# A gated time-mix and expert kernel on one core: the pad fill moved ahead of Wo, the expert loop's row addresses moved two tiles ahead, the last stage's shared products regrouped, and half of its row loads moved to ScalarE's queue

## The chip, the core and the metric

The kernel runs on 1 core of one Trainium2 chip. The metric is device time in microseconds. In the rows PE is TensorE, DVE is VectorE, ACT is ScalarE, POOL is GpSimd and SP is SyncE, which here only issues DMAs.

## What is computed

The input x has 4 batches of 1024 tokens with 256 features: 4096 tokens, or 32 tiles of 128 tokens, or 8 groups of 4 tiles. Cut to what matters:

```
xn = layernorm(x)
# time mix
xt = layernorm(xn) * ln_w + ln_b ; x_prev = xt shifted by one token
K, V, R = mixes of xt and x_prev, times Wk, Wv, Wr ; R = sigmoid(R)
S[t] = S[t-1] * decay + K[t]
s = xn + (R * (S * first + K) * V) @ Wo.T
# experts
scores = sigmoid(xn @ router.T) ; two of eight experts per token (grouped top-k), weights w1, w2
routed = w1 * expert_a(xn) + w2 * expert_b(xn),  expert(x) = (silu(x @ gate) * (x @ up)) @ down
shared = (silu(xn @ sw_gate) * (xn @ sw_up)) @ sw_down
out = x + s * silu(routed + shared)
```

## The kernel before, in words

The work has four stages. **First** (to about 65 us of the profiled span) x is loaded, normalised, sent through the shared expert's gate and up products (the result h_all stays in SBUF) and through the router. SP issues all loads in one order: x in eight chunks, the expert weights, wa (Wr, Wv and Wk), then a wait for the fifth expert's low part, `experts_lo_set`, the load of wo (L321), and then the fill of `sorted_rows` in DRAM with pad rows (L325, 9,159 KB), which waits for wa to have landed.

**Second** comes the time mix, group by group: z and its transposes on PE (L1186), the projections (L1221), the scan on DVE (L993), Wo's product (L1128 to L1130, L1235). Beside it POOL scatters each token's row twice to its places in `sorted_rows` (L454), eight scatters a group. It starts when the fill has landed (`pads_out`) and the places are known (`places_set`, L787 and L790 on DVE). Among the scatters POOL adds the time mix's result to the rows, `add_y` (L441): group 0's after two groups of scatters, group 1's after three; groups 2 to 5 are added by DVE (L1010), groups 6 and 7 by POOL again. `copy_y` on ACT (L616) copies Wo's product out of its bank into y_new and waits until `add_y` of the group before has read y_new, and PE waits for that copy.

**Third** is the expert loop over 71 sorted tiles, three steps deep: in step s PE transposes tile s (L1339), multiplies tile s-1 by gate and up, turns tile s-2 (L1358) and multiplies tile s-3 by down. DVE computes each tile's target rows, dest (L1066), and POOL scatters the finished tile to `expert_rows` (L466). `xring` and `dest` are rings of eight.

**Last** the rows of each token's two experts are loaded back, 1,024 KB for each group (L359; group 0 in four pieces), into six slots. Per tile PE adds h_all times shared_down ("shared part", L1385) and the first expert's row times a diagonal of weights ("first part", L1389) in PSUM. DVE adds the second expert's row (`gate_sum`, L1080), ACT applies silu (L709), DVE multiplies by s (`gate_product`, L1089), POOL adds x (L479), SP stores. DVE's order is written out: sum 0, product 0, sum 1, sum 2, product 1, sum 3, product 2, and so on to sum 6, product 5. Each sum waits for all four first parts of its group (`first_done`). Group 0 has four PSUM banks and later groups two each, in rotation, so that PE starts group g from 3 on when product g-4 has been taken (`gated_set`, L1413; group 3 when product 0 has).

A matmul of the last stage is two instructions in the trace, so four tiles' parts are eight. Before the first rows are there, PE issues the eight shared parts of group 0 and of half the tiles of groups 1 and 2, twice over; the first pass is overwritten by the second.

Of the kernel before, what the change touches and what calls it, by code (L numbers as in the profile page):

```python
# [35 lines left out]
ds = bass.ds  # L36
# [75 lines left out]
def gated_time_mix_kernel(nc, x, vectors, bias, router, wo, wr_wv_wk, expert_w, out):  # L112
# [6 lines left out]
    with ExitStack() as ctx:  # L119
# [177 lines left out]
        def group_banks(g):  # L297

            if g == 0:
                return bank[:, 0:GT, 0:C]  # L300
            at_ = 2 * ((g + 1) % 4)
            return bank[:, at_:at_ + 2, :].rearrange("p b (t c) -> p (b t) c", c=C)
# [6 lines left out]
        def _(sp):  # L309
# [5 lines left out]
            for e in range(0, EXPERTS, 4):  # L315
                sp.dma_start(stage[:, e:e + 4], expert_w[:, e:e + 4]).then_inc(experts_in[e // 4], 16)
            sp.dma_start(wa[:], wr_wv_wk).then_inc(wa_in, 16)


            sp.wait_ge(experts_lo_set, 5)  # L320
            sp.dma_start(wo_f, wo).then_inc(attn_in, 16)  # L321

            sp.wait_ge(pad_set, 3)
            sp.wait_ge(wa_in, 16)
            sp.dma_start(sorted_rows.rearrange("(i p) c -> p i c", p=P),  # L325
                         pad_row[:].unsqueeze(1).to_broadcast([P, SORTED_TILES, ROW])).then_inc(pads_out, 16)


# [34 lines left out]
            for t in range(GT):  # L363
                load_y(0, t, 1, y_first[t])
            for g in range(1, GROUPS):
                if g >= Y_SLOTS:
                    sp.wait_ge(first_done, g - Y_SLOTS + 1)
                    sp.wait_ge(sum_set, g - Y_SLOTS + 1)
                load_y(g, 0, GT, y_in[g % Y_SLOTS])
# [114 lines left out]
        def _(act):  # L484
# [219 lines left out]


            def gate_silu(part, tiles, g):
                act.wait_ge(sum_set, part + 1)
                there = group_banks(g)[:, tiles]
                nc.scalar.activation(there, there, ACT.Silu).then_inc(silu_y_set, 1)  # L709

            for g in range(GROUPS - 1):
                gate_silu(g, slice(0, GT), g)
            gate_silu(GROUPS - 1, slice(0, 2), GROUPS - 1)
            gate_silu(GROUPS, slice(2, GT), GROUPS - 1)

# [100 lines left out]
        def _(dve):  # L816
# [221 lines left out]
            def step(s):  # L1038
                u = s

                def has(d):
                    return 0 <= s - d < SORTED_TILES
# [5 lines left out]
                if has(1):  # L1048
                    dve.wait_ge(e_silu_set, s)
                    if has(3):  # L1050
                        dve.wait_ge(e_ht_done, s - 2)
                    nc.vector.tensor_tensor(h_t[:, (u - 1) % 2, :], bank[:, 2 + (u - 1) % 2, INNER:2 * INNER],  # L1052
                                            silu_t[:, (u - 1) % 2, :], ALU.mult).then_inc(e_h_set, 1)
                if has(2):
                    dve.wait_ge(e_hhi_set, s - 1)
                    nc.vector.tensor_tensor(mid_lo[:, u % 2, 0:INNER], bank[:, 4 + u % 2, 0:INNER],  # L1056
                                            f32(mid_hi[:, u % 2, 0:INNER]), ALU.subtract).then_inc(e_hlo_set, 1)
                if has(3):
                    slot = (u - 3) % XRING

                    dve.wait_ge(xring_in[slot], 2 * (s - 3 - slot) + 16)
                    if has(3 + XRING):

                        dve.wait_ge(yring_out[slot], 2 * (s - 3 - slot))

                    nc.vector.scalar_tensor_tensor(dest[:, slot:slot + 1], xring[:, slot, C + 1:C + 2],  # L1066
                                                   my_place[:, ds(s - 3, 1)], xring[:, slot, C:C + 1],
                                                   ALU.is_equal, ALU.add).then_inc(dest_set, 1)
                if has(3) and (u - 3) % 2 == 1:
# [53 lines left out]
        def _(pe):  # L1123
# [258 lines left out]

            def shared_part(g, t, alone=False):
                tile = g * GT + t
                nc.tensor.matmul(sum_of(g, t), h_all[:, tile * P:(tile + 1) * P], shared_down[:], start=True, stop=alone)  # L1385

            def first_part(g, t):
                y_landed(g, t)
                mm = nc.tensor.matmul(sum_of(g, t), diagonals[:, g * GT + t, :],  # L1389
                                      y_slots[g % 2][:, g // 2 % (Y_SLOTS // 2), t, 0:C], start=False, stop=True)  # L1390
                if t == GT - 1 or g == GROUPS - 1 and t % 2 == 1:
# [5 lines left out]
            pe.wait_ge(diagonal_set, TILES)  # L1397
            for turn in range(2):
                if turn == 0:
                    pe.wait_ge(e_lo_set, SORTED_TILES)  # L1400
                    pe.wait_ge(e_h_set, SORTED_TILES)
                for t in range(GT):
                    shared_part(0, t, turn == 0)
                if turn == 0:
                    pe.wait_ge(e_hlo_set, SORTED_TILES)
                    for b in range(2):
                        pe.wait_ge(e_y_set[b], (SORTED_TILES + 1 - b) // 2)
                for g in (1, 2):
                    for t in (0, 2):
                        shared_part(g, t, turn == 0)  # L1410
            for g in range(GROUPS):
                if g >= 3:
                    pe.wait_ge(gated_set, max(1, g - 3))  # L1413
                for t in range(GT):
                    if g >= 3 or g >= 1 and t % 2 == 1:
                        shared_part(g, t)
                    first_part(g, t)


# [32 lines left out]
```

## Time and profile before

| what | us |
|---|---|
| median of 3 runs | 362.42 (361.4 to 362.68) |
| profiled execution, its own time | 361.68 |
| its span | 359.9 |
| PE busy | 312.0 (87%) |
| DVE busy | 272.6 (76%) |
| ACT busy | 207.0 (57%) |
| POOL busy | 183.7 (51%) |
| expert loop on PE, first to last matmul | 195.3 to 308.0 |
| that is, for 74 steps | 112.7 |
| last stage on PE | 308.0 to 346.8 |

The profiled execution's time is 1.78 us more than its span and 0.74 us under the median. Times in the rows are us from the span's start. Lines L... are those of the listing above. The share of PE is high throughout, so what counts is where PE stands still and where its clock falls.

### The profile page before, as it was taken

What the parts mean: (1) busy time and instruction counts of PE and PEld (TensorE: products, weight loads), DVE (VectorE), ACT (ScalarE), POOL (GpSimd) and SP (SyncE); (2) the same over time, 40 slices, a digit from 0 to 9 for tenths busy, and PEclk for the clock granted to TensorE, in tenths of its full rate; (3) what the DMA queues carried; (4) which work ended last, traced back from release to release, by engine and by line L of the source; (5) the groups of instructions that cost most, each with busy time, mean ns of one, the idle gap of its engine ahead of it and who ended that gap; (6) DMA issues with size and microseconds to landing.
All of it is one profiled execution on the core that took longest, in us unless ns stands there. A gap on an engine that the chain in (4) does not pass through costs nothing.

```text
span 359.9 us, 6436 instructions
## 1 busy us (share of the span) xinstructions
PE 312.0 (87%) x1679; PEld 234.4 (65%) x1679; DVE 272.6 (76%) x725; ACT 207.0 (57%) x503; POOL 183.7 (51%) x194
## 2 busy tenths in 40 slices
PE   5597988875999399999998999999999999959950
PEld 5375666333645255555654899999999999728840
DVE  3887787999979369999997387888777877126890
ACT  3697787929562664674622677777777776112230
POOL 3214163000377887777762266666666666402670
PEclk9699899996999799999999999999999999979995
DMA  7970003999422222222224067777776675299953
GB/s 247 379 323 0 3 0 84 305 314 270 136 86 88 74 88 101 92 103 95 98 88 117 3 165 233 212 219 211 222 250 194 205 219 187 65 326 386 360 179 117
DMA packets 44097, 61.60 MB, mean 171 GB/s; under 512 B 4637, under 2 KB 35232, under 8 KB 43808
## 3 DMA queue, kind: packets, MB, share of 16 engines
q1 hardware_dynamic: 37152, 44.32, 40.7%
q0 software_dynamic: 6480, 16.85, 12.8%
q8 instruction: 16, 0.26, 0.3%
q14 instruction: 17, 0.14, 0.1%
q10 hardware_dynamic: 432, 0.02, 0.1%
HBM read 30.76 MB, written 31.33 MB: 173 GB/s over the span
## 4 chain that ended last, share of the span: by engine, by line
PE 56%; DMA 14%; DVE 8%; POOL 8%; ACT 6%; issue 5%; SPq 1%; ACTq 0%; POOLq 0%; DVEq 0%
PE bank L1221 11%; DMA sorted_rows<-pad_row 10%; PE bank L1128 9%; PE bank L1130 8%; PE bank L1129 8%; POOL sorted_rows L454 5%; PE bank L1339 5%; PE bank L1389 3%; ACT rows L497 3%; PE bank L1385 3%; PE bank L1358 2%; DMA wx_lo<-expert_rows 2%; PE bank L1140 2%; PE bank L1186 1%; DMA rows<-x 1%
## 5 line engine op out<-in xcount | busy, mean ns | idle before, releaser
L454 POOL DMA_INDIRECT sorted_rows<-rows,place x64 | 68.9, 1077 | 56.3 <-DMA sorted_rows<-pad_row 37.4
L466 POOL DMA_INDIRECT expert_rows<-scratch,dest x71 | 69.9, 985 | 37.8 <-issue 21.4
L1221 PE MATMUL bank<-scratch,wa 128*128 128x512 f32 x96 | 46.7, 632 | 3.0 <-DVE scratch L950 2.0
L1128 PE MATMUL bank<-wx_hi,in_hi 128*128 x142 | 46.2, 326 | 0.3 <-DVE in_lo L1046 0.3
L1046 DVE TENSOR_TENSOR in_lo<-bank,in_hi 128x256 fp32r<-128x256 f32 x71 | 30.0, 423 | 13.3 <-ACT in_hi L683 11.9
L1130 PE MATMUL bank<-wx_hi,in_lo 128*128 x142 | 40.0, 282 | 0.0
L1129 PE MATMUL bank<-wx_lo,in_hi 128*128 x142 | 39.9, 281 | 0.0
L1221 PEld LDWEIGHTS bank<-scratch,wa 128*128 128x128 f32 x96 | 18.7, 205 | 23.7 <-issue 21.2
L688 ACT ACTIVATE scratch<-bank 128x128 f32<-128x128 f32 x71 | 19.7, 278 | 23.8 <-PE bank L1130 23.8
L1221 PE MATMUL bank<-xring,wa 128*128 128x512 f32 x64 | 29.7, 596 | 1.9 <-ACT scratch L609 1.2
L1052 DVE TENSOR_TENSOR scratch<-bank,scratch 128x128 f32<-128x128 f32 x71 | 20.7, 292 | 13.0 <-ACT scratch L688 6.8
L683 ACT CAST in_hi<-bank 128x256 fp32r<-128x256 f32 x71 | 26.7, 376 | 6.8 <-PE bank L1339 6.5
L1339 PE MATMUL bank<-ident,xring 128*128 128x128 f32 x142 | 27.5, 276 | 0.8 <-issue 0.2
L1128 PEld LDWEIGHTS bank<-wx_hi,in_hi 128*128 128x128 f32 x142 | 26.7, 188 | 1.9 <-issue 1.0
L709 ACT ACTIVATE bank<-bank 128x1024 f32<-128x1024 f32 (+1 forms) x9 | 8.2, 913 | 32.7 <-DVE bank L1080 32.7
L1129 PEld LDWEIGHTS bank<-wx_lo,in_hi 128*128 128x128 f32 x142 | 26.9, 190 | 0.0
L1130 PEld LDWEIGHTS bank<-wx_hi,in_lo 128*128 128x128 f32 x142 | 26.7, 188 | 0.0
L1128 PE MATMUL bank<-wx_hi,mid_hi 128*128 x71 | 26.0, 366 | 0.2 <-DVE mid_lo L1056 0.2
L404 POOL TENSOR_TENSOR rstd<-tmp_a,rstd 128x4 f32<-128x4 f32 x8 | 8.7, 1093 | 33.2 <-DVE tmp_a L855 33.2
L479 POOL TENSOR_TENSOR scratch<-scratch,rows 128x1024 f32<-128x1024 f32 x5 | 10.9, 2175 | 22.6 <-DVE rows L1089 22.6
L1385 PE MATMUL bank<-shared_down,h_all 128*128 128x256 f32 x80 | 21.8, 386 | 0.0
L1221 PEld LDWEIGHTS bank<-xring,wa 128*128 128x128 f32 x64 | 11.6, 190 | 14.7 <-issue 13.6
(197 smaller groups left out, 859.8 us busy)
## 6 DMA issues: line engine op xcount, KB each, us to landing
sorted_rows<-pad_row SPq DMA_DIRECT2D x1, 9159.0 KB, 34.5
xring<-sorted_rows SPq DMA_DIRECT2D x71, 129.0 KB, 2.6
rows<-x SPq DMA_DIRECT2D x8, 512.0 KB, 7.9
wx_lo<-expert_rows SPq DMA_DIRECT2D x4, 1024.0 KB, 11.7
scratch<-expert_w SPq DMA_DIRECT2D x2, 1536.0 KB, 12.0
wx_hi<-expert_rows SPq DMA_DIRECT2D x3, 1024.0 KB, 14.5
scratch<-x SPq DMA_DIRECT2D x5, 512.0 KB
out<-scratch SPq DMA_DIRECT2D x5, 512.0 KB, 5.7
```

What stands on the lines that cost most here:

```text
L454: nc.gpsimd.indirect_dma_start(sorted_rows, bass.IndirectOffsetOnAxis(ap=place[:, t:t + 1], axis=0), rows[:, t, :], None).then_inc(scatter ...
L466: nc.gpsimd.indirect_dma_start(expert_rows, bass.IndirectOffsetOnAxis(ap=dest[:, r:r + 1], axis=0), yring[:, r % YRING, :], None, bounds_c ...
L683: nc.scalar.copy(in_hi[:, u % 2, 0:C], bank[:, u % 2, 0:C]).then_inc(e_hi_set, 1)
L688: nc.scalar.activation(silu_t[:, (u - 1) % 2, :], bank[:, 2 + (u - 1) % 2, 0:INNER], ACT.Silu).then_inc(e_silu_set, 1)
L1046: nc.vector.tensor_tensor(in_lo[:, u % 2, 0:C], bank[:, u % 2, 0:C], f32(in_hi[:, u % 2, 0:C]), ALU.subtract).then_inc(e_lo_set, 1)
L1052: nc.vector.tensor_tensor(h_t[:, (u - 1) % 2, :], bank[:, 2 + (u - 1) % 2, INNER:2 * INNER], silu_t[:, (u - 1) % 2, :], ALU.mult).then_inc ...
L1128: nc.tensor.matmul(out_ap, hi_l, hi_r, start=first_, stop=False)
L1129: nc.tensor.matmul(out_ap, hi_l, lo_r, start=False, stop=False)
L1130: return nc.tensor.matmul(out_ap, lo_l, hi_r, start=False, stop=last_)
L1221: mm = nc.tensor.matmul(bank[:, bank_no, :], wa[:, w, k, d * P:(d + 1) * P], mixed[:, k * GROUP:(k + 1) * GROUP], start=k == 0, stop=k == ...
L1339: mm = nc.tensor.transpose(bank[:, u % 2, k * P:(k + 1) * P], xring[:, slot, k * P:(k + 1) * P], ident[:])
L1385: nc.tensor.matmul(sum_of(g, t), h_all[:, tile * P:(tile + 1) * P], shared_down[:], start=True, stop=alone)
```

## The change

Four edits.

1. SP issues the pad fill directly behind wa and waits for `experts_lo_set` and loads wo after it.
2. In the expert loop DVE computes dest for tile s-1, between h_t and mid_lo, and no longer for tile s-3 behind mid_lo. The wait for the slot's earlier scatter, `yring_out`, moves with it: from the scatter of tile s-11 to that of tile s-9.
3. In the last stage every group has two banks, 2(g mod 4) and the next. PE issues the shared parts of groups 0 to 3, all four tiles each, before the first rows are there, once. Behind the first parts of group g, from 1 to 4, it waits for `gated_set` g, which is product g-1, and issues the shared parts of group g+3. Both tiles of a bank form one accumulation.
4. ACT issues the loads of groups 1, 3 and 5, after the last piece of group 0 has landed, and that of group 7 behind its silu of group 1. SP keeps groups 0, 2, 4 and 6.

```
         def group_banks(g):
-            if g == 0:
-                return bank[:, 0:GT, 0:C]
-            at_ = 2 * ((g + 1) % 4)
+            at_ = 2 * (g % 4)
...
-            sp.wait_ge(experts_lo_set, 5)
-            sp.dma_start(wo_f, wo).then_inc(attn_in, 16)
             sp.wait_ge(pad_set, 3)
             sp.wait_ge(wa_in, 16)
             sp.dma_start(sorted_rows...pad_row...).then_inc(pads_out, 16)
+            sp.wait_ge(experts_lo_set, 5)
+            sp.dma_start(wo_f, wo).then_inc(attn_in, 16)
...
-            for g in range(1, GROUPS):
+            for g in range(2, GROUPS, 2):
                 if g >= Y_SLOTS:
                     sp.wait_ge(first_done, g - Y_SLOTS + 1)
                     sp.wait_ge(sum_set, g - Y_SLOTS + 1)
...
+            for n in range(YRING):
+                act.wait_ge(yring_out[n], 16 * ((SORTED_TILES - n + YRING - 1) // YRING))
+            act.wait_ge(e_down_done, SORTED_TILES)
+            act.wait_ge(y_first[GT - 1], 16)
+            for g in range(1, Y_SLOTS, 2):
+                load_y(g)
...
             for g in range(GROUPS - 1):
                 gate_silu(g, slice(0, GT), g)
+                if g == 1:
+                    act.wait_ge(first_done, g + 1)
+                    load_y(g + Y_SLOTS)
...
+            pe.wait_ge(e_lo_set, SORTED_TILES)
+            shared_parts(0)
+            pe.wait_ge(e_h_set, SORTED_TILES)
+            shared_parts(1)
+            pe.wait_ge(e_hlo_set, SORTED_TILES)
+            shared_parts(2)
+            for b in range(2):
+                pe.wait_ge(e_y_set[b], (SORTED_TILES + 1 - b) // 2)
+            shared_parts(3)
             for g in range(GROUPS):
-                if g >= 3:
-                    pe.wait_ge(gated_set, max(1, g - 3))
                 for t in range(GT):
-                    if g >= 3 or g >= 1 and t % 2 == 1:
-                        shared_part(g, t)
                     first_part(g, t)
+                if g >= 1 and g + 3 < GROUPS:
+                    pe.wait_ge(gated_set, g)
+                    shared_parts(g + 3)
```

In the rows of order below, L numbers of the changed kernel are its own: L1395 is the shared part, L1400 the first part, L319 the pad fill, L323 the load of wo.

SP's queue at the end of the first stage, before:

```order
L317 DMA wa<-wr_wv_wk 128x1536
L321 DMA scratch<-wo 128x512 [waits experts_lo_set]
L325 DMA sorted_rows<-pad_row 128x71x258 [waits wa_in,pad_set]
L336 DMA xring<-sorted_rows 128x258 [waits scattered5,scattered4,scattered6,scattered3,scattered7,scattered2,r_done,scattered1,scattered0]
L336 DMA xring<-sorted_rows 128x258 x3
```

and after:

```order
L315 DMA wa<-wr_wv_wk 128x1536
L319 DMA sorted_rows<-pad_row 128x71x258 [waits wa_in,pad_set]
L323 DMA scratch<-wo 128x512 [waits experts_lo_set]
L333 DMA xring<-sorted_rows 128x258 [waits scattered5,scattered4,scattered6,scattered3,scattered7,scattered2,r_done,scattered1,scattered0]
L333 DMA xring<-sorted_rows 128x258 x3
```

The fill no longer stands behind the wait for `experts_lo_set`; the load of wo now stands behind the fill.

PE in the last stage, from the rows of group 2 (y_in2) to those of group 3 (y_in3), before:

```order
L1389 MATMUL bank<-wx_hi,diagonals 128x256 [waits y_in2]
L1385 MATMUL bank<-shared_down,h_all 128x256
L1389 MATMUL bank<-wx_hi,diagonals 128x256 x2
L1385 MATMUL bank<-shared_down,h_all 128x256
L1389 MATMUL bank<-wx_hi,diagonals 128x256
L1385 MATMUL bank<-shared_down,h_all 128x256 [waits gated_set]
L1389 MATMUL bank<-wx_lo,diagonals 128x256 [waits y_in3]
```

and after:

```order
L1400 MATMUL bank<-wx_hi,diagonals 128x256 [waits y_in2]
L1400 MATMUL bank<-wx_hi,diagonals 128x256 x3
L1395 MATMUL bank<-shared_down,h_all 128x256 [waits gated_set]
L1395 MATMUL bank<-shared_down,h_all 128x256 x3
L1400 MATMUL bank<-wx_lo,diagonals 128x256 [waits y_in3]
L1400 MATMUL bank<-wx_lo,diagonals 128x256 x3
L1395 MATMUL bank<-shared_down,h_all 128x256 [waits gated_set]
```

Both have a wait for `gated_set` between groups 2 and 3, but its count differs: 1 (product 0) before, 2 (product 1) after. The next one asks for 1 before and 3 after.

## Rows read from the trace of the kernel before

**Rows 1.** Chain that ended last, in order of time: start, us, what.

```profile
59.74 34.52 DMA sorted_rows<-pad_row
...
314.56 7.96 DMA wx_lo<-expert_rows
```

**Rows 2.** SP: what its queue waited for; and issues with KB, us to landing.

```profile
SPq L321 <- DVE wx_lo L866: 47.2, 1, 47.2
...
xring<-sorted_rows SPq DMA_DIRECT2D x71, 129.0 KB, 2.6
...
wa<-wr_wv_wk SPq DMA_DIRECT2D x1, 768.0 KB, 14.9
```

**Rows 3.** Timeline of SP, start of span: start, us, line, operation.

```profile
11.62 0.43 SPq L317 DMA_DIRECT2D wa<-wr_wv_wk  x1
```

**Rows 4.** Timeline of POOL; in brackets idle time before, and releaser.

```profile
94.56 1.24 POOL L454 DMA_INDIRECT sorted_rows<-rows,place  x1 [37.38 <-DMA sorted_rows<-pad_row]
...
117.71 2.19 POOL L441 TENSOR_TENSOR rows<-scratch,rows 128x1024 f32<-128x1024 f32 x1
```

**Rows 5.** Timeline of DVE, where the places are complete.

```profile
80.75 0.19 DVE L790 TENSOR_SCALAR rows<-my_place 128x32 f32<-128x32 f32 x1
```

**Rows 6.** Timeline of ACT: the first reader of wo; copy_y, group 1.

```profile
69.05 0.61 ACT L659 CAST wo_hi<-scratch 128x512 fp32r<-128x512 f32 x1
...
119.98 0.58 ACT L616 COPY scratch<-bank 128x512 f32<-128x512 f32 x1 [9.43 <-POOL rows L441]
```

**Rows 7.** Timeline of PE, time mix: last projection of group 2, then z transposes.

```profile
112.83 3.60 PE L1221 MATMUL bank<-xring,wa 128*128 128x512 f32 x8
122.81 1.97 PE L1186 MATMUL bank<-ident,diagonals 128*128 128x128 f32 x8 [6.39 <-ACT scratch L616]
...
139.27 1.04 PE L1186 MATMUL bank<-ident,diagonals 128*128 128x128 f32 x8
...
153.91 1.04 PE L1186 MATMUL bank<-ident,diagonals 128*128 128x128 f32 x8
```

**Rows 8.** Expert loop, DVE and PE timelines: mid_lo of tile 67, its down product.

```profile
303.57 0.28 DVE L1056 TENSOR_TENSOR mid_lo<-bank,mid_hi 128x128 fp32r<-128x128 f32 x1
303.77 0.21 DVE L1066 SCALAR_TENSOR_TENSOR dest<-xring,my_place 128x1 uint32<-128x1 f32 x1
...
304.29 0.36 PE L1128 MATMUL bank<-wx_hi,mid_hi 128*128 x1
```

**Rows 9.** Timeline of PE, last stage.

```profile
307.99 7.07 PE L1385 MATMUL bank<-shared_down,h_all 128*128 128x256 f32 x32
...
318.56 2.24 PE L1389 MATMUL bank<-wx_hi,diagonals 128*128 128x256 f32 x4 [1.69 <-DMA wx_hi<-expert_rows]
322.57 1.22 PE L1389 MATMUL bank<-wx_lo,diagonals 128*128 128x256 f32 x2 [1.77 <-DMA wx_lo<-expert_rows]
...
325.90 0.59 PE L1385 MATMUL bank<-shared_down,h_all 128*128 128x256 f32 x2
```

**Rows 10.** Timeline of DVE, last stage: sums (L1080) and products (L1089).

```profile
329.55 1.66 DVE L1080 SCALAR_TENSOR_TENSOR bank<-wx_hi,weight,bank 128x256 f32<-128x256 f32 x4 [0.93 <-PE bank L1389]
331.13 1.22 DVE L1089 TENSOR_TENSOR rows<-bank,rows 128x1024 f32<-128x1024 f32 x1
333.01 1.66 DVE L1080 SCALAR_TENSOR_TENSOR bank<-wx_lo,weight,bank 128x256 f32<-128x256 f32 x4 [0.66 <-PE bank L1389]
...
343.37 1.67 DVE L1080 SCALAR_TENSOR_TENSOR bank<-wx_hi,weight,bank 128x256 f32<-128x256 f32 x4 [0.66 <-PE bank L1389]
```

**Rows 11.** Stretches of 1 us, PE: stretch, us, busy (instructions), clock, DMA share, GB/s.

```profile
121.00:122.00 1.00, 0.00 (x0) 0.50 0.40 140
...
127.00:128.00 1.00, 1.00 (x3) 0.67 0.38 132
```

**Rows 12.** The same view, last stage.

```profile
319.00:320.00 1.00, 0.99 (x3) 0.50 1.02 379
...
325.00:326.00 1.00, 1.00 (x5) 0.68 1.05 387
```

More of the change, by code:

```diff
@@ L703, in _, with load_y @@
             run_steps(step, after)
+            def load_y(g):
+                act.dma_start(y_slots[g % 2][:, g // 2 % (Y_SLOTS // 2), :],
+                              expert_tiles[:, g * GT:(g + 1) * GT, :]).then_inc(y_in[g % Y_SLOTS], 16)
+            for n in range(YRING):
[4 more added lines that the diff above has]
+                load_y(g)
             def gate_silu(part, tiles, g):
@@ L1053, in step @@
                                             silu_t[:, (u - 1) % 2, :], ALU.mult).then_inc(e_h_set, 1)
+                    slot = (u - 1) % XRING
+                    dve.wait_ge(xring_in[slot], 2 * (s - 1 - slot) + 16)
+                    if has(1 + XRING):
+                        dve.wait_ge(yring_out[slot], 2 * (s - 1 - slot))
+                    nc.vector.scalar_tensor_tensor(dest[:, slot:slot + 1], xring[:, slot, C + 1:C + 2],
+                                                   my_place[:, ds(s - 1, 1)], xring[:, slot, C:C + 1],
+                                                   ALU.is_equal, ALU.add).then_inc(dest_set, 1)
                 if has(2):
@@ L1057, in step @@
                                             f32(mid_hi[:, u % 2, 0:INNER]), ALU.subtract).then_inc(e_hlo_set, 1)
[L1058 to L1068, printed above, removed]
                 if has(3) and (u - 3) % 2 == 1:
@@ L1381, in y_landed, with shared_parts @@
                     pe.wait_ge(y_in[g % Y_SLOTS], 16 if g % Y_SLOTS == 0 else 16 * (g // Y_SLOTS + 1))
-            def shared_part(g, t, alone=False):
-                tile = g * GT + t
-                nc.tensor.matmul(sum_of(g, t), h_all[:, tile * P:(tile + 1) * P], shared_down[:], start=True, stop=alone)
+            def shared_parts(g):
+                for t in range(GT):
+                    tile = g * GT + t
+                    nc.tensor.matmul(sum_of(g, t), h_all[:, tile * P:(tile + 1) * P], shared_down[:],
+                                     start=t % 2 == 0, stop=False)
             def first_part(g, t):
@@ L1389, in first_part @@
                 mm = nc.tensor.matmul(sum_of(g, t), diagonals[:, g * GT + t, :],
-                                      y_slots[g % 2][:, g // 2 % (Y_SLOTS // 2), t, 0:C], start=False, stop=True)
+                                      y_slots[g % 2][:, g // 2 % (Y_SLOTS // 2), t, 0:C], start=False, stop=t % 2 == 1)
                 if t == GT - 1 or g == GROUPS - 1 and t % 2 == 1:
@@ L1397, in _ @@
             pe.wait_ge(diagonal_set, TILES)
[L1398 to L1401, printed above, removed]
-                for t in range(GT):
[L1403 to L1411, printed above, removed]
-                if g >= 3:
-                    pe.wait_ge(gated_set, max(1, g - 3))
-                for t in range(GT):
-                    if g >= 3 or g >= 1 and t % 2 == 1:
-                        shared_part(g, t)
+            pe.wait_ge(e_lo_set, SORTED_TILES)
[7 more added lines that the diff above has]
+            shared_parts(3)
+            for g in range(GROUPS):
+                for t in range(GT):
                     first_part(g, t)
+                if g >= 1 and g + 3 < GROUPS:
+                    pe.wait_ge(gated_set, g)
+                    shared_parts(g + 3)
 def kernel(**inputs):
```

## The prediction, made blind

> **What bounds the kernel now.** I read the chain of waits first, then the timelines of the engines at its two places that are not PE, then the clock over short stretches. Outside these places the chain runs through PE, which the change leaves alone.
>
> The first place is the pad fill. It runs on the chain for 34.52 us [rows 1] because its queue stood 47.2 us before the load of wo [rows 2]. POOL's first scatter waits 37.38 us for it and starts at 94.56 [rows 4]. The places the scatters need are complete at 80.75 + 0.19 = 80.94 [rows 5]. Sixteen scatters and 23.15 us later POOL adds group 0, at 117.71 [rows 4]; ACT's copy waits 9.43 us for that [rows 6], and PE waits 6.39 us for the copy [rows 7].
>
> The second place is the last stage. PE spends 7.07 us on shared parts that cover the wait for rows, waits for group 0's rows at 318.56 and for group 1's at 322.57 [rows 9], and from then on it works through. DVE's sums then follow PE at a pace of 333.01 - 329.55 = 3.46 us a group and wait 0.66 us each time for PE [rows 10]. So from 322.6 on the stage is PE's: sixteen instructions a group at 7.07 / 32 = 0.221 us [rows 9].
>
> **The change, part by part.**
>
> *Pad fill first.* The new start is wa's landing: issued at 11.62 [rows 3], 14.9 us to landing [rows 2], so 26.5. With 34.5 us [rows 1] it lands at 61.0, long before 80.94. POOL's first scatter then starts at about 81.2, some 13.4 us sooner. Its 16 scatters end and the addition starts at 104.3 and ends at 106.5. ACT reached the copy at 119.98 - 9.43 = 110.55 [rows 6], so nothing is left of its wait, nor of PE's 6.39 us. There is more: PE's clock is at half in the gap (0.50 at 121) and comes back within 127 to 128 [rows 11]. The turn after the gap takes 139.27 - 122.81 = 16.46 us and the next one 153.91 - 139.27 = 14.64 [rows 7], 1.82 us less for the same work. The sum is 6.39 + 1.82 = 8.2 us, and I take it whole: PE's projection before the gap ended at 116.4 [rows 7], and the next late thing, the copy of group 1's second half, is then bounded by PE's own product, no longer by POOL. The bounds are 6.4 us, if the clock falls anyway, and 8.6. Later scatters run 13 us ahead of a time mix that moves only 8 us, so they cannot become late. wo is issued just before 59.7 as now [rows 1] and, 256 KB behind a fill that landed at 61.0, is there by about 63; ACT first reads it at 69.05 [rows 6], and the 6 us between hide it. Without them it would cost what it is late by.
>
> *dest two tiles sooner.* The number of instructions is the same. dest takes at most 0.21 us of DVE and now precedes mid_lo. mid_lo of tile 67 ends at 303.57 + 0.28 = 303.85 and PE takes it at 304.29 [rows 8]: 0.44 us of room for 0.21. Queued behind the moved wait for `yring_out` are mid_lo, the copy of y and the next tile's in_lo, and PE waits for all of these. The wait asks for a scatter issued about five steps earlier, 7.6 us at 112.7 / 74 = 1.52 us a step; the nearest landing in the rows is 2.6 us for as many bytes [rows 2], so it is met. The other end, DVE waiting there, has no row. POOL is not released sooner at the end of the loop, because it also needs the copy of y. I take 0, with -0.2 to +0.5.
>
> *Shared parts of four groups ahead.* The cover is unchanged: 32 instructions before, 32 after. Behind the first rows PE has 8 shared parts, 16 instructions, fewer: 3.5 us of its work is gone. But what it waits for changes. The wait for `gated_set` behind group g's first parts asks for product g-1, and DVE's written order puts product g-1 behind sum g, which waits for group g's first parts. So for g = 2, 3 and 4 PE must stand through a sum and a product, and DVE must then stand through PE's shared parts and first parts. Queued behind PE's wait are the first parts of group g+1, which the next sum waits for. For g = 1 it asks for product 0, which DVE runs ahead of sum 1; that is met.
>
> One such turn costs: sum to product 331.13 - 329.55 = 1.58, product 1.22 [rows 10], together 2.80; eight shared and eight first instructions, 16 x 0.221 = 3.54 [rows 9]; two handovers of about 0.05. That is 6.45 us against the 3.46 of now. PE stands 2.9 us in each turn. A stand of 1.69 us was enough for the half clock at 318.56 [rows 9, 12], and after the stand before 322.57 eight instructions took 325.90 - 322.57 = 3.33 us [rows 9] where eight at full clock take 1.77; the clock was back within 325 to 326 [rows 12]. So I add 1.6 us a turn: 8.05 us. The bounds are 6.45 (the clock holds) and 6.45 + 3.54 = 10.0 (it stays at half).
>
> *Odd groups from ACT's queue.* ACT waits for group 0's last piece, which is there when PE takes it, by 318.56 [rows 9], and its first load is issued 0.43 us later [rows 3], at 319.0. SP's queue then holds groups 2 and 4. Group 1 was next in line and landed at 314.56 + 7.96 = 322.5 [rows 1]. The engines are full from 319 on, at 379 GB/s [rows 12], so 1.05 MB takes 2.8 us alone and 5.5 us at half share. A small load takes 2.6 us to land, 0.3 of it data (129 KB) [rows 2], so 2.3 us are fixed. Alone, group 1 lands at 319.0 + 2.3 + 2.8 = 324.1; at half share at 326.8; as the last of three behind group 0's landing, at 318.5 + 3 x 2.8 = 326.9, the same. I take 326.8, 4.3 us later than now, since groups 2 and 4 are both queued. The landing of the other odd groups (group 3 a shared 5.5 us behind) is hidden by the turns. ACT's three issues, 0.43 us each, end well before PE has group 1.
>
> The Trainium skill, page "DMA: Bandwidth & Descriptors", section "Issuing engines are not separate DMA queues", says that DMAs started from different engines run on the same 16 DMA engines and interleave, and that starting them from several engines saves only the sequencer's time. By that rule group 1 lands at the shared time and not at the time alone. No row here has both queues busy, so this trace does not show it.
>
> **The sum.** Group 1's first parts start at 326.8; 3.33 us at half clock, then group 4's shared and group 2's first parts, 3.54 us: sum 2 starts at 333.7. Three turns of 8.05 bring sum 5 to 357.8. From there no wait for a bank is left, and DVE is the slower one: 2.80 to sum 6, at 360.6. It starts at 343.37 now [rows 10], and what follows it keeps its length. The last stage loses 17.2 us. With the 8.2 us of the time mix the span is 359.9 - 8.2 + 17.2 = 368.9 and the time, 1.78 us above the span, 370.7. The median before is 0.74 us over the profiled execution, so I expect the median of after between 370 and 371.5.
>
> **The rivals.**
>
> *The clock holds and group 1 lands alone.* Three turns of 6.45 save 4.8 us, and 324.1 for 326.8 another 2.7: the last stage loses 9.7 us, the time is 363.2, and about 366 with one of the two. For it: the stands are short, 2.9 us. Against it: after 1.69 us the clock was at half [rows 12]. Chance 0.17.
>
> *The wait for the bank costs nothing (the other side).* If product g-1 is ready when PE asks for it, the removed shared parts count and DVE bounds the stage at 2.80 a group: sum 6 at 329.55 + 4 x 2.80 = 340.75, 2.6 us sooner, or 1.7 us later if group 1 is late by 4.3. The time is 361.7 - 8.2 - 2.6 = 350.9, or 355.2. It decides where a turn costs less than 3.46 + 8.2 / 3 = 6.2 us. Against it stands the order of DVE's sums and products, in which product g-1 never comes before sum g. Chance 0.07, which also covers a gain of the first part larger than I see.
>
> *The fill's gain does not come.* Another wait holds PE at 116.4, or the fill is slowed among the first stage's loads. Then the full loss shows: 370.7 + 8.2 = 378.9. Against it: wa is the last load in front of the fill, and nothing but wo follows [rows 2, 3]. Chance 0.05.
>
> *The clock stays at half through the turns.* 3 x (10.0 - 8.05) = 5.8 us more: 376.5. Chance 0.08.
>
> **How the numbers follow.** My forecast has 0.63. The range takes the forecast with both neighbours of the clock's and the landing's bounds but not their joint lower end: 364.5 to 376.5. About 0.5% (1.8 us) is what a measurement of this kernel can tell from no change. Faster by more than that has 0.07, within it 0.06 (the lowest part of the first rival), slower 0.87.
>
> **What would show each step.** Right: the fill starts near 26.5 and the first scatter near 81; no wait of PE above 1 us between 116 and 123; the expert loop starts about 8 us sooner and takes the same 112.7 us; in the last stage three idle stretches of PE of about 2.9 us released by DVE's product, three of DVE of 3.6 us and more released by the first parts, and a granted clock that falls in them. Wrong: PE's waits there under 1 us, sums 3.5 us or less apart, or a first-group landing before 324 on the scale of before. Wrong in the first part: PE still waits in the copy's place, or DVE waits at dest in the loop.

## The result and the profile after

| | before | after |
|---|---|---|
| median of 4 runs each, side by side | 362.55 us | 374.33 us |
| profiled execution: time, span, mean granted clock | 361.68, 359.9, 0.943 | 374.08, 372.3, 0.935 |
| first shared part of the last stage starts | 307.99 | 301.09 |
| from there to sum 6 | 35.38 us | 54.69 us |

The changed kernel is slower: the ratio of its time to the kernel before is 1.032, with a 95% interval of 1.028 to 1.037. The prediction was 370.7, so the time came out 3.6 us above it and inside its range. The last two lines of the table hold the whole change of the span: 6.9 us come back before the last stage and 19.3 are lost in it, 12.4 together.

**The time mix.** The timeline of SP after (start, us, line, operation) shows wa, the fill and wo:

```profile
12.29 0.43 SPq L315 DMA_DIRECT2D wa<-wr_wv_wk  x1
26.61 0.38 SPq L319 DMA_DIRECT2D sorted_rows<-pad_row  x1
59.12 0.33 SPq L323 DMA_DIRECT2D scratch<-wo  x1
```

and the timeline of POOL after, the first scatter and the addition of group 0, as in [rows 4] (idle time before and releaser in brackets):

```profile
81.58 1.24 POOL L451 DMA_INDIRECT sorted_rows<-rows,place  x1 [24.57 <-issue]
...
102.24 2.20 POOL L438 TENSOR_TENSOR rows<-scratch,rows 128x1024 f32<-128x1024 f32 x1
```

The fill starts 33 us sooner, and the scatters are now released by their places, not by the fill. PE after, the same stretch as [rows 7]:

```profile
86.48 7.95 PE L1229 MATMUL bank<-scratch,wa 128*128 128x512 f32 x12 [2.62 <-DVE scratch L962]
...
102.88 1.04 PE L1194 MATMUL bank<-ident,diagonals 128*128 128x128 f32 x8
...
111.86 1.95 PE L1229 MATMUL bank<-xring,wa 128*128 128x512 f32 x4 [1.37 <-ACT scratch L606]
...
118.51 1.04 PE L1194 MATMUL bank<-ident,diagonals 128*128 128x128 f32 x8
...
132.53 1.04 PE L1194 MATMUL bank<-ident,diagonals 128*128 128x128 f32 x8
...
146.78 1.04 PE L1194 MATMUL bank<-ident,diagonals 128*128 128x128 f32 x8
```

The 6.39 us in front of the transposes are gone. The turns that took 20.56 (from 102.25 to 122.81), 16.46 and 14.64 us before take 15.63, 14.02 and 14.25 here. In between stands a new wait of 1.37 us, for ACT's sigmoid. The trace shows where it comes from. The same DVE product and the same sigmoid, before:

```profile
101.52 0.69 DVE L979 TENSOR_TENSOR scratch<-scratch 128x512 f32<-128x512 f32 x1
...
108.74 0.58 ACT L609 ACTIVATE scratch<-bank 128x512 f32<-128x512 f32 x1
```

and after:

```profile
102.15 2.84 DVE L991 TENSOR_TENSOR scratch<-scratch 128x512 f32<-128x512 f32 x1
...
111.14 0.58 ACT L606 ACTIVATE scratch<-bank 128x512 f32<-128x512 f32 x1
```

POOL's addition of group 0, moved forward by 15 us, now runs from 102.24 to 104.44, beside this product. The product takes 2.84 us for 0.69 and ends 0.55 us behind the addition. ACT copies the product before it comes to the sigmoid, and the sigmoid starts 2.4 us later than before. It is so in all nine traces with the fill moved: the product beside the addition takes 2.57 to 2.90 us. In the five others nothing of DVE runs beside this addition, and the product takes 0.69. No run moved the addition alone.

**The last stage.** The chain of waits after, its end (start, us, what), against the tail of [rows 1]:

```profile
312.42 9.83 DMA wx_lo<-expert_rows
322.29 3.78 PE bank L1400 x8
326.07 2.32 PE bank L1395 x8
328.39 1.74 PE bank L1400 x8
330.16 1.66 DVE bank L1088 x4
331.82 1.14 DVE rows L1097
333.00 2.87 PE bank L1395 x8
335.87 2.55 PE bank L1400 x8
338.45 1.66 DVE bank L1088 x4
340.11 1.14 DVE rows L1097
341.29 3.42 PE bank L1395 x8
344.71 1.74 PE bank L1400 x8
346.47 1.66 DVE bank L1088 x4
348.14 1.14 DVE rows L1097
349.32 1.99 PE bank L1395 x8
351.31 1.74 PE bank L1400 x8
353.08 1.66 DVE bank L1088 x4
```

Read it downwards. Group 1's rows take 9.83 us from issue to landing. Then, three times over, a sum, a product, eight instructions of shared parts and eight of first parts follow each other, each waiting for the one above: nothing overlaps. The waits table of the stage after (total, times, longest) names the two causes:

```profile
PE bank L1400 <- DMA wx_lo<-expert_rows: 9.2, 1, 9.2
PE bank L1395 <- DVE rows L1097: 8.6, 3, 2.9
```

The three turns last 8.29, 8.02 and 6.61 us. They differ by PE's granted clock alone: DVE's part is the same in each, and from the first shared part to the next sum, sixteen PE instructions, it is 5.45, 5.18 and 3.76 us. The stretches of 6 us after, PE (stretch, us, busy, clock, DMA share, GB/s):

```profile
332.00:338.00 6.00, 5.00 (x15) 0.72 0.36 125
338.00:344.00 6.00, 3.12 (x8) 0.73 0.00 0
344.00:350.00 6.00, 3.12 (x14) 0.98 0.26 87
```

From sum 5 on DVE is the slower one, 2.70 us to sum 6 where it was 3.46.

### The profile page after: what moved, and what is told of

Read it like the earlier page. It is cut to its first block, busy times and chain, and to the rows that moved or that the text cites. A ratio compares the mean times of both kernels' runs of the same rounds, so it can differ in the third digit from the quotient of the medians.

```text
span 372.3 us, 6407 instructions
## 1 busy us (share of the span) xinstructions
PE 309.0 (83%) x1663; PEld 231.5 (62%) x1663; DVE 274.7 (74%) x725; ACT 206.9 (56%) x503; POOL 182.7 (49%) x194
## 4 chain that ended last, share of the span: by engine, by line
PE 64%; DVE 15%; DMA 6%; ACT 5%; issue 5%; POOL 1%; SPq 1%; ACTq 0%; DVEq 0%; POOLq 0%
PE bank L1229 18%; PE bank L1136 9%; PE bank L1138 8%; PE bank L1137 8%; PE bank L1347 5%; PE bank L1400 3%; PE bank L1395 3%; ACT rows L494 3%; DMA wx_lo<-expert_rows 3%; DVE bank L1088 3%; PE bank L1148 2%; PE bank L1366 2%; PE bank L1243 2%; DVE rows L1097 2%; DMA rows<-x 2%
## 5 line engine op out<-in xcount | busy, mean ns | idle before, releaser
L451 POOL DMA_INDIRECT sorted_rows<-rows,place x64 | 67.8, 1059 | 43.5 <-issue 43.3
L1058 DVE TENSOR_TENSOR in_lo<-bank,in_hi 128x256 fp32r<-128x256 f32 x71 | 29.9, 422 | 12.9 <-ACT in_hi L680 12.4
L1395 PE MATMUL bank<-shared_down,h_all 128*128 128x256 f32 x64 | 17.9, 438 | 8.6 <-DVE rows L1097 8.6
L600 ACT CAST mid_hi<-scratch 128x512 fp32r<-128x512 f32 x12 | 7.4, 619 | 25.3 <-DVE scratch L991 25.3
```

Source lines behind the costliest of these rows:

```text
L451: nc.gpsimd.indirect_dma_start(sorted_rows, bass.IndirectOffsetOnAxis(ap=place[:, t:t + 1], axis=0), rows[:, t, :], None).then_inc(scatter ...
L1058: nc.vector.tensor_tensor(in_lo[:, u % 2, 0:C], bank[:, u % 2, 0:C], f32(in_hi[:, u % 2, 0:C]), ALU.subtract).then_inc(e_lo_set, 1)
```

## The experiments

Every kernel was compared with the kernel before in the same rounds. "Group 1" is when PE starts group 1's first parts, and "length" when sum 6 starts, both counted in the profiled execution from the first shared part of the last stage; "turns" are the steps from sum 2 to 5. The ratios are to the kernel before.

| kernel | time, us | ratio | 95% interval | group 1 | turns | length |
|---|---|---|---|---|---|---|
| before | 362.55 | | | 14.58 | 3 x 3.45 | 35.38 |
| after | 374.33 | 1.0322 | 1.0277 to 1.0368 | 21.20 | 8.29, 8.02, 6.61 | 54.69 |
| e1 fill first, alone | 355.74 | 0.9764 | 0.9729 to 0.9799 | 14.83 | 3 x 3.45 | 37.04 |
| e2 places, alone | 363.69 | 0.9992 | 0.9972 to 1.0012 | 14.35 | 3 x 3.46 | 35.61 |
| e3 shared parts, alone | 375.5 | 1.0293 | 1.0243 to 1.0343 | 14.73 | 8.29, 8.09, 6.60 | 48.39 |
| e4 ScalarE's queue, alone | 370.65 | 1.0179 | 1.0138 to 1.0219 | 20.42 | 3 x 3.45 | 42.26 |
| e5 shared parts one group later | 361.09 | 0.9917 | 0.9889 to 0.9944 | 20.96 | 3 x 3.46 | 41.07 |
| e6 ScalarE does not wait | 371.86 | 1.0195 | 1.0137 to 1.0254 | 15.98 | 8.29, 9.58, 8.22 | 52.91 |
| e7 group 4 held back | 370.55 | 1.0187 | 1.0135 to 1.0240 | 18.07 | 6.60, 6.60, 6.61 | 49.11 |
| e8 best version | 353.9 | 0.9730 | 0.9702 to 0.9758 | 14.25 | 3 x 3.45 | 34.29 |
| e9 all but the fill | 380.26 | 1.0498 | 1.0456 to 1.0539 | 21.62 | 6.60, 6.61, 6.60 | 52.67 |
| e10 changed kernel again | 373.77 | 1.0306 | 1.0275 to 1.0337 | 20.82 | 8.29, 8.16, 6.60 | 54.67 |
| e11 as e1, again | 356.27 | 0.9819 | 0.9792 to 0.9847 | 14.42 | 3 x 3.45 | 36.43 |
| e12 as e8, again | 354.8 | 0.9778 | 0.9754 to 0.9802 | 14.71 | 3 x 3.45 | 35.26 |

The kernel before had 364.05 us beside e1 to e4, 363.99 beside e5 to e8 and 362.28 beside e9 to e12.

### One part at a time

**e1**, the kernel before with the fill moved:

```
-            sp.wait_ge(experts_lo_set, 5)
-            sp.dma_start(wo_f, wo).then_inc(attn_in, 16)
             sp.wait_ge(pad_set, 3)
...
+            sp.wait_ge(experts_lo_set, 5)
+            sp.dma_start(wo_f, wo).then_inc(attn_in, 16)
```

> The kernel before with the first edit alone: the pad fill ahead of the wait and the load of wo. Theory A (each edit acts where the prediction put it): the traces of before and after put the first transposes of the expert loop at 195.3 and 188.1, 7.2 us apart, and the rest of the kernel is as before, so 362.5 - 7.2 = 355.3, between 354.3 and 356.3; PE's wait of 6.4 us for the copy on ScalarE is gone. Theory B (the gain of 7.2 us comes from another edit, the places in the expert loop for instance): 362 to 363. Theory C (the fill's gain is given back in the last stage, which then starts on other timing): 358 to 362.

Measured: 355.74 us, ratio 0.976. Its last stage starts at 301.08, as in the changed kernel, so all of the earlier start comes from this edit. The new wait for ACT's sigmoid comes with it, in the timeline of PE of e1:

```profile
111.05 1.95 PE L1221 MATMUL bank<-xring,wa 128*128 128x512 f32 x4 [1.49 <-ACT scratch L609]
```

**e2**, dest two tiles sooner:

```
+                    slot = (u - 1) % XRING
...
+                                                   my_place[:, ds(s - 1, 1)], xring[:, slot, C:C + 1],
...
-                    slot = (u - 3) % XRING
...
-                                                   my_place[:, ds(s - 3, 1)], xring[:, slot, C:C + 1],
```

> The kernel before with the second edit alone: dest computed two tiles sooner. Theory A: nothing waits for it, 362.5 within 0.5 us, and the expert loop lasts 112.7 us as before. Theory B (the moved wait for the scatter holds VectorE and with it the loop): the loop is longer by 1 us or more, 363.5 to 366. Theory C (GpSimd's scatters finish sooner): 361.0 to 362.0, with the last scatter starting up to 1.3 us sooner behind the last matmul of the loop.

Measured: ratio 0.999, interval 0.997 to 1.001. The edit has no effect that this comparison can tell.

**e3**, the shared parts of four groups ahead, with all rows on SP's queue:

```
-            at_ = 2 * ((g + 1) % 4)
+            at_ = 2 * (g % 4)
...
+                if g >= 1 and g + 3 < GROUPS:
+                    pe.wait_ge(gated_set, g)
+                    shared_parts(g + 3)
```

> The kernel before with the third edit alone: shared parts of four groups ahead, two banks a group; all rows of the last stage still come by SyncE's queue. Theory A (the loss is mainly the three serial turns of TensorE and VectorE): group 1 lands where it did, sums 2 to 5 are 22 to 24 us apart in all where they were 10.4, and sum 5 to sum 6 is 2.7 for 3.5: 362.5 + 12.6 - 0.8 = 374.3, between 373 and 376. Theory B (the loss is from ScalarE's queue, and TensorE's wait for a bank is hidden while rows arrive): sums 3.5 us apart or less and a time of 359 to 363. Theory C (the turns exist but the clock holds when group 1 is not late): sums 6.5 us apart, 370 to 372.

Measured: ratio 1.029. Group 1 is in its place, and the turns are there in full. PE in the last stage of e3:

```profile
324.12 3.78 PE L1390 MATMUL bank<-wx_lo,diagonals 128*128 128x256 f32 x8 [2.20 <-DMA wx_lo<-expert_rows]
...
334.94 2.76 PE L1385 MATMUL bank<-shared_down,h_all 128*128 128x256 f32 x8 [2.88 <-DVE rows L1087]
...
343.23 3.48 PE L1385 MATMUL bank<-shared_down,h_all 128*128 128x256 f32 x8 [2.88 <-DVE rows L1087]
...
351.32 2.00 PE L1385 MATMUL bank<-shared_down,h_all 128*128 128x256 f32 x8 [2.88 <-DVE rows L1087]
```

So the turns do not need the late rows. From sum 2 to 5 they cost 22.98 - 10.36 = 12.6 us, as in the changed kernel.

**e4**, the odd groups' rows on ScalarE's queue, with the shared parts as before:

```
-            for g in range(1, GROUPS):
+            for g in range(2, GROUPS, 2):
...
+            act.wait_ge(y_first[GT - 1], 16)
+            for g in range(1, Y_SLOTS, 2):
+                load_y(g)
```

> The kernel before with the fourth edit alone: groups 1, 3, 5 and 7 loaded from ScalarE's queue after group 0 has landed. Theory A: group 1 reaches TensorE 6 to 7 us later than before, as in the changed kernel (21.2 us behind the first shared part for 14.6), and from there the stage keeps TensorE's pace: 362.5 + 6.6 = 369.1, between 367.5 and 370.5. Theory B (the late landing was covered up by the serial turns or caused by them): group 1 lands within 2 us of before, 361.5 to 364.5. Theory C (later groups arrive late too, since two queues share the engines): TensorE waits again at group 3, more than 371.

Measured: ratio 1.018, about 6.5 us. Group 1 is 5.8 us late. From its start to sum 2 it is 8.02 us for 6.98, and from there the stage is as it was, with sums 3.45 us apart. PE in the last stage of e4:

```profile
319.79 1.31 PE L1404 MATMUL bank<-wx_hi,diagonals 128*128 128x256 f32 x4 [1.17 <-DMA wx_hi<-expert_rows]
329.99 1.22 PE L1404 MATMUL bank<-wx_lo,diagonals 128*128 128x256 f32 x2 [8.89 <-DMA wx_lo<-expert_rows]
```

### Taking each cause out of the changed kernel

**e5**, the shared parts asked for one group later:

```
-                if g >= 1 and g + 3 < GROUPS:
-                    pe.wait_ge(gated_set, g)
-                    shared_parts(g + 3)
+                if g >= 2 and g + 2 < GROUPS:
+                    pe.wait_ge(gated_set, g - 1)
+                    shared_parts(g + 2)
```

> The changed kernel, in which PE issues the shared products of group g+2 after the wait for gated(g-1), for g = 2 to 5, in place of those of group g+3 after the wait for gated(g). So a group's shared parts are no longer asked for in the same turn in which DVE has to finish the group before. Theory A (the three serial turns of PE and DVE cost what lies between sums 2 and 5): group 1 stays late (sum 2 near 330.2, as in the changed kernel), then the sums follow 2.8 to 3.5 us apart in place of 8.3, 8.0, 6.6 and 2.7: sum 6 starts 341.4 to 344.0 for 355.8, so the time is 374.3 - 14.4 to 374.3 - 11.8, 360 to 362.5, and no idle stretch of 2.88 us released by DVE's product is left. Rival B (the last stage is long because the loads of the odd groups come late, and the turns only fill waits that stand anyway): at least 370. Between the two the share of each can be read off.

Measured: 361.09 us, ratio 0.992, the middle of what theory A gave. PE in the last stage of e5:

```profile
323.08 3.78 PE L1400 MATMUL bank<-wx_lo,diagonals 128*128 128x256 f32 x8 [8.61 <-DMA wx_lo<-expert_rows]
326.65 2.68 PE L1400 MATMUL bank<-wx_hi,diagonals 128*128 128x256 f32 x8
329.17 1.89 PE L1395 MATMUL bank<-shared_down,h_all 128*128 128x256 f32 x8
```

Group 1 is as late as in the changed kernel, and behind it PE never stands again. Three changed lines are worth 13.6 us of the length. Rival B falls: the turns are a cost of their own.

**e6**, ScalarE's loads at the same time as SP's:

```
             act.wait_ge(e_down_done, SORTED_TILES)
-            act.wait_ge(y_first[GT - 1], 16)
```

> The changed kernel without ScalarE's wait for the landing of group 0 before its first row loads: groups 1, 3 and 5 are issued from ScalarE's queue at the same time as SP issues 0, 2 and 4. Theory A (both queues are served by the same DMA engines, and group 1 is late because it is issued last, behind 2 MB that SP had put in): group 0 and group 1 then share the engines from the start and land together near 314 to 316; sum 0 comes some 2 us later, group 1 some 6 us sooner, sum 2 starts at about 323 to 325 for 330.2, and the time is 367 to 369. Rival B (a load on ScalarE's queue is slow whatever stands beside it): group 1 still lands near 320 and the time stays within 1.5 us of 374.3. Rival C (a half share of each queue all along: group 1 lands sooner, but groups 2 and 3 later, and the turns take the wait back): 371 to 373.

Measured: 371.86 us, ratio 1.020, between theory A and rival C. PE in the last stage of e6:

```profile
313.80 1.22 PE L1399 MATMUL bank<-wx_hi,diagonals 128*128 128x256 f32 x2 [3.21 <-DMA wx_hi<-expert_rows]
...
316.63 1.22 PE L1399 MATMUL bank<-wx_hi,diagonals 128*128 128x256 f32 x2 [0.23 <-DMA wx_hi<-expert_rows]
317.64 2.60 PE L1399 MATMUL bank<-wx_lo,diagonals 128*128 128x256 f32 x8
322.01 1.99 PE L1394 MATMUL bank<-shared_down,h_all 128*128 128x256 f32 x8 [1.76 <-DVE rows L1096]
```

On the table's scale PE has group 1 5.2 us sooner, and the last piece of group 0 3.7 us later (316.63 - 301.66 = 14.97, for 312.37 - 301.09 = 11.28). What one queue wins the other loses, so rival B, a queue that is slow in itself, falls. Sum 2 starts at 325.77 for 330.16, where theory A had 323 to 325. One reason stands in the last line: with group 0 so late, product 0 is late too, and PE waits 1.76 us for it before group 4's shared parts, a wait that the changed kernel does not have. The turns took 3.2 us of the gain back: all three ran at a lower clock for part of the time.

**e7**, SP holds group 4's load until group 1 has landed:

```
+                if g == 4:
+                    sp.wait_ge(y_in[1], 16)
                 load_y(g, 0, GT, y_in[g % Y_SLOTS])
```

> The changed kernel, in which SP issues the load of group 4 only when group 1 has landed, so that 1 MB less (1 of the 3 MB in flight) stands beside group 1's load. Theory A (group 1 is late by what the other queue moves meanwhile; group 4's part of that is what moved past group 2's end): group 1 lands 2 to 3.3 us sooner, near 319 to 320 for 322.3, and the time is 371 to 372.5. Rival B (the lateness is of ScalarE's queue itself, or group 4's rows do not move before group 1's anyway): group 1 lands within 0.5 us of 322.3, the time is 374 to 374.6.

Measured: 370.55 us, ratio 1.019; the profiled span is 4.8 us shorter than that of the changed kernel. Group 1 reaches PE 3.1 us sooner, at the upper end of what theory A gave for it; the time is 0.5 us below theory A's. PE in the last stage of e7:

```profile
319.92 3.78 PE L1402 MATMUL bank<-wx_lo,diagonals 128*128 128x256 f32 x8 [5.84 <-DMA wx_lo<-expert_rows]
...
331.29 1.99 PE L1397 MATMUL bank<-shared_down,h_all 128*128 128x256 f32 x8 [2.88 <-DVE rows L1099]
```

The turns here take 6.60 us each, at full clock, with the same 2.88 us of waiting. That was in no theory. In the profiled executions it is worth as much as the landing: 3.1 us from group 1 and 3.1 from the turns, less 0.7 from group 1 to sum 2 (8.53 us for 7.87) and 0.8 by which the last stage starts later, are the 4.8. The medians are only 3.8 us apart, and the four executions of e7 lie between 367.87 and 371.98 us, so the turns need not have run at full clock in all of them. The clock is read from the stretches of 6 us of e7, PE:

```profile
332.00:338.00 6.00, 3.12 (x15) 1.00 0.41 145
338.00:344.00 6.00, 3.62 (x16) 1.00 0.26 87
```

### Do the parts add up, and the best version

**e8** and **e12** are the changed kernel with e5's lines, and with all rows back on SP's queue:

```
-            for g in range(2, GROUPS, 2):
+            for g in range(1, GROUPS):
...
-            act.wait_ge(y_first[GT - 1], 16)
-            for g in range(1, Y_SLOTS, 2):
-                load_y(g)
```

> A version that keeps what gained (the pad fill ahead of Wo, the places sooner), puts all row loads of the last stage back on SP's queue, and has four groups' shared parts started ahead, but each later group's shared products asked for one group later, as in e5. Measured so far: the pad fill alone gives 355.7 (ratio 0.9764). Theory A (the turns and group 1's queue are all that made the last stage long, and without them the shared products ahead fill PE's waits at the stage's start): sums 1 to 6 follow 2.8 to 3.46 us apart, the time is 353 to 355, ratio 0.970 to 0.975. Rival B (the last stage is then paced by the row loads or by PE's work, which is the same in sum): 355.7 within 0.7 us. Rival C (the regrouping costs something also without the turns, as more shared work stands ahead of group 0's and 1's outputs): over 357.

> The version with the pad fill ahead of Wo, the places sooner, all rows on SP's queue and each later group's shared products one group later, once more, beside the kernel before it here. So far 0.973 [0.970, 0.976]. In the traces its sum 6 starts 335.30 for 338.12, so 2 to 3 us less than the kernel before it here is expected; the rival is that this was within the spread of the runs: within 0.7 us.

> The pad fill ahead of Wo alone once more, as the partner of the next kernel. If the shared products one group later and the regrouped output of group 0 and 1 are worth something, this is slower than the next kernel by 1 to 3 us; if the last stage's loads and work set its length either way, both are within 0.7 us. Ratio so far 0.9764, expected again 0.973 to 0.980.

Measured: e8 353.9 us and e12 354.8, against 355.74 for e1 and 356.27 for **e11**, which is e1 once more. The version is 1.8 us under e1, which ran in another comparison, and 1.5 us under e11, which ran in the same one. That is inside what e8 and e11 had expected and under the 2 to 3 us of e12. The intervals of each pair overlap, but both pairs have the same sign and so do the traces: the length is 34.29 and 35.26 for 37.04 and 36.43. What is won lies between the start of group 1's first parts and sum 1: 3.82 us in e8 and e12, 5.53 in e1 and e11. PE in the last stage of e8:

```profile
315.26 3.78 PE L1385 MATMUL bank<-wx_lo,diagonals 128*128 128x256 f32 x8 [2.23 <-DMA wx_lo<-expert_rows]
318.83 2.61 PE L1385 MATMUL bank<-wx_hi,diagonals 128*128 128x256 f32 x8
321.29 1.89 PE L1380 MATMUL bank<-shared_down,h_all 128*128 128x256 f32 x8
```

Behind the late rows stand only first parts, no shared parts, while the clock is still coming back, so sum 1 starts at 319.08 where e1 has 321.44. Shared parts ahead do help by some 1.5 us, if nothing has to wait for their banks.

**e9**, the changed kernel with the fill and wo in their old order:

```
+            sp.wait_ge(experts_lo_set, 5)
+            sp.dma_start(wo_f, wo).then_inc(attn_in, 16)
             sp.wait_ge(pad_set, 3)
...
-            sp.wait_ge(experts_lo_set, 5)
-            sp.dma_start(wo_f, wo).then_inc(attn_in, 16)
```

> The changed kernel with the pad fill put back behind Wo: all the other parts stand. Theory A (the parts act on different places and add up): it is slower than the changed kernel beside it by what the expert loop starts earlier there, 7 to 8.5 us; from the single parts its ratio to the kernel before is 1 + 0.029 + 0.018 - 0.001 = 1.046, about 380.8 us for 364. Rival B (the fill's gain is smaller in company of the other parts, which would explain why the whole change lost 3.2% where the single parts sum to 2.3%): it lies within 6 us of the changed kernel beside it. Rival C (the excess lies in the last stage, where the late group and the turns make each other worse): it lies 7 to 8.5 us over the changed kernel, and over 1.046 + 0.005.

**e10**, the changed kernel again:

> The changed kernel itself, beside its undone part and the best version. So far 1.0322 [1.0277, 1.0368] against the kernel before. If that stands apart from the sum of the single parts (1.0228) for a reason, it comes again at 1.029 to 1.036; if it was the uncertainty of the comparisons, it comes at 1.023 to 1.029.

Measured: e9 380.26 us, ratio 1.050, and e10 373.77, ratio 1.031. The changed kernel's ratio comes again, above the 1.0228 to which the single parts add up. With the fill's second measurement, e11's 0.9819 for e1's 0.9764, they add up to 1.0283, inside the interval of e10. e9 agrees with the sum of its parts, 1.046, at the lower end of its interval. So nothing here needs the parts to make each other worse, but the ratios leave room for 1 to 3 us of it. In the lengths there is none: e3 adds 13.0 us and e4 6.9, 19.9 for the 19.3 of the changed kernel. e9 is 6.5 us over e10, which lies between theory A's 7 and rival B's 6. In the profiled executions it is 5.5, and the trace says why that is less than theory A's: the last stage of e9 starts at 308.51, 7.4 us later than after, but its three turns run at full clock and save 3.1 us of that. PE in the last stage of e9:

```profile
330.13 3.78 PE L1400 MATMUL bank<-wx_lo,diagonals 128*128 128x256 f32 x8 [9.61 <-DMA wx_lo<-expert_rows]
...
341.50 1.99 PE L1395 MATMUL bank<-shared_down,h_all 128*128 128x256 f32 x8 [2.88 <-DVE rows L1097]
```

## Why the prediction was right, and where it missed

**The fill first: right in its mechanism, 1.0 us too high.** The fill was to start near 26.5 and the first scatter near 81.2; they start at 26.61 and 81.58. The gain was put at 8.2 us, the wait of 6.39 and 1.82 of clock. PE has 7.1 us at 146.78 for 153.91, and the expert loop starts 7.2 us sooner. "I take it whole" is the step that missed. The clock gave more, 2.44 + 0.39 = 2.8 us in the two turns after the gap. But the turn with the gap became only 20.56 - 15.63 = 4.9 us shorter, since PE now waits 1.37 us for ACT's sigmoid, and 0.6 us were lost before it (102.88 for 102.25), where twelve projections took 7.95 us for 7.09. The 0.6 are no part of the edit: the same projections took 7.02 us in e1 and 8.10 in e2, where the fill stands as before. The sigmoid wait is part of it: 1.35 to 1.50 us in every trace with the fill moved, and at this place none in those without. So what failed in "I take it whole" is its reason, that the next late thing "is then bounded by PE's own product, no longer by POOL". POOL's addition still costs PE time, no longer because the copy waits for it, but because it now runs beside a product of DVE that takes 2.84 us for 0.69. The last stage starts only 6.9 us sooner, as the expert loop took 113.0 us for 112.7; in e1, without the other edits, it took 112.9. wo stayed hidden: ACT reads it at 68.87, without a wait. e1 and e11 put the whole edit at 8.6 and 6.6 us by their ratios.

**The places: right.** e2 shows no effect.

**The turns: right in the mechanism, 24.15 us foretold and 22.92 measured.** e3 has them without the late rows, and e5 takes them away. The parts of a turn fit: DVE's 2.80, PE's wait of 2.88 each, and 6.45 at full clock, measured 6.60. What was wrong is "I add 1.6 us a turn": it was 1.7, 1.4 and 0. The third turn of the changed kernel ran at full clock. That product 0 is ready when PE asks for it held in the changed kernel and not in e6, where PE waited 1.76 us.

**Group 1 from ScalarE's queue: right in its mechanism, too low by 2.3 us.** The load is issued at 312.42. 319.0 was foretold on the scale of before, which is 312.1 on this one, so that part held. It then took 9.83 us to PE where I had 2.3 + 5.5 = 7.8. The failed step is the half share. If the same 2.3 us are fixed, 1.05 MB took 7.5 us. At the 385 GB/s of the stretch from 314 to 320 alone it would be 2.7, so its estimated share is a little over a third. In flight beside it, by the issues, were groups 2 and 4 on SP's queue and, issued right behind it on its own, 3 and 5. With group 4 held back in e7, PE has group 1 7.01 us after its issue (319.92 - 312.91), an estimated 0.6 of the engines by the same working. Which transfer held the rest was not separated. The Trainium skill, page "DMA: Bandwidth & Descriptors", section "Issuing engines are not separate DMA queues", says that DMAs started from different engines run on the same 16 DMA engines. e6 agrees, where group 1 came 5.2 us sooner and group 0 3.7 us later. A second queue changed who lands first and added no bandwidth to speak of: 391 GB/s from 314 to 320 in e6 with both queues busy, 387 with one queue [rows 12].

**The sum.** The last stage was to lose 17.2 us and lost 19.3: group 1 6.6 for 4.3 (+2.3), from its start to sum 2 7.9 for 6.9 (+1.0, the shared and first parts still at the lower clock), the turns 22.9 for 24.15 (-1.2), sum 5 to sum 6 2.70 for 2.80 (-0.1). That is +2.0; the last stage starts 6.9 us sooner for 8.2, which is another 1.3, and the span came out 3.4 us over the 368.9. Of the rivals, the first one's "about 366 with one of the two" holds for the clock alone (365.9); for the landing alone the same working gives 368.0. "The clock holds" was right for one turn in three of this kernel and for all of e7 and e9; "the wait for the bank costs nothing" falls with e3 and e5.

## What to carry to other kernels

Before a wait for a buffer is moved, write down which step of the other engine frees it and what that step itself waits for. Here one group more in advance asked for a product that stood behind the very sum PE had just fed, and moving the request back by one group gave 13.6 us. A load that is needed next belongs at the front of the queue; from another engine's queue it shares full DMA engines with the loads that are needed later. And work that a removed wait sets free runs beside something new: look up in the timeline what that is.

## What the runs showed of the hardware that was not expected

The same turn, with the same wait of 2.88 us in it, ran at full clock in e7 and e9 (6.60 us three times) and partly at half in the changed kernel, e3 and e10 (8.29, then 8.02 to 8.16, then 6.60), and in e6 all three were longer (8.29, 9.58, 8.22). A stand of PE therefore costs between nothing and 3.0 us more than its own length, and what decides it is open. Two profiles of the changed kernel have nearly the same turns, but each profile shows one execution, and the six executions of e9 spread from 377.5 to 382.99 us with mean granted clocks from 0.936 down to 0.918, so the turns may well differ from one execution to the next. PE's wait for group 1 was 5.84 us in e7, 9.61 in e9 and 9.23 in the changed kernel, which does not order them. What does go with the turns is how late the clock came back before the first of them: the eight shared parts behind group 1 took 3.03 and 3.02 us in e7 and e9, 2.36 to 2.61 in the changed kernel, e3 and e10, and 1.83 in e6, where the clock was back already. In the first of these three groups no turn was longer than 6.61 us, in the second the first two were, and in e6 all three. No run tests whether the one is the cause of the other.

A DVE product of two operands, 0.69 us elsewhere, took 2.57 to 2.90 us in the nine traces in which an addition on POOL of 2.2 us ran beside it. A small copy on DVE that came beside the addition of group 1 ended within 0.05 us of it (it took 0.57 us in the kernel before, 0.55 in e9 and 1.22 in e3, for 0.17 in e2, where it starts only as that addition ends).
